# Softmax weights of two edge layers written to a PSUM bank as well, and read there by the product

### What does this kernel compute?

```python
def _L0_gnn_ref(x, src, dst, W_src, b_src, W_dst, b_dst, attn):
    ...
    e = feat_src[s_idx] + feat_dst[d_idx]
    e = jnp.where(e > 0, e, NEG_SLOPE * e)
    score = jnp.einsum('ehd,hd->eh', e, attn)
    smax = jax.ops.segment_max(score, d_idx, num_segments=N)
    es = jnp.exp(score - smax[d_idx])
    denom = jax.ops.segment_sum(es, d_idx, num_segments=N)
    alpha = es / denom[d_idx]
    msg = alpha[:, :, None] * feat_src[s_idx]
    out = jax.ops.segment_sum(msg, d_idx, num_segments=N)
    out = jax.nn.relu(out)
    return out.reshape(N, H * D)
```

### What was edited?

Both softmax stages get one PSUM tile `wx` (one bank). ScalarE computes the exponentials of a chunk twice: first into `wx`, slot by slot with the heads innermost, and then, as before, into columns 128 to 131 of the rows, where the sums of line 1126 take them. The product of line 1101 reads the weights from `wx`; its other operand and its output are the rows in SBUF as before. It waits for three activations of the chunk instead of two.

```diff
@@ edge_phase
             scp = [ph.ps(f"scp{z}", [P, 512]) for z in range(2)]
+            wx = ph.ps("wx", [P, 512])
...
-                    v.wait_ge(exp_done, c1 * 2)
+                    v.wait_ge(exp_done, c1 * 3)
                     ch.step(v.tensor_tensor(rq[:, :, 0:D].rearrange("p j (h c) -> p j h c", h=HEADS), rq[:, :, 0:D].rearrange("p j (h c) -> p j h c", h=HEADS),
-                                            bc_last(rq[:, :, 128:132], HDIM), ALU.mult))
+                                            bc_last(wx[:, 0:JC * HEADS].rearrange("p (j h) -> p j h", h=HEADS), HDIM), ALU.mult))
...
                         act.wait_ge(exp_arg, n + 1)
+                        act.activation(wx[:, 0:JC * HEADS].rearrange("p (j h) -> p h j", h=HEADS), df[:, :, 0:JC], ACT.Exp).then_inc(exp_done, 1)
                         act.activation(R[q][:, :, 128:132].rearrange("p j h -> p h j"), df[:, :, 0:JC], ACT.Exp).then_inc(exp_done, 1)
                         act.activation(rc[:, :].unsqueeze(2), df[:, :, JC:JC + 1], ACT.Exp).then_inc(exp_done, 1)
```

### Where does the old version spend its time?

The page is one execution under the profiler, slowest core; times in us unless marked ns, Lnnn a source line. Parts: engine busy times, 40 slices in busy tenths (PEclk is TensorE's granted clock), DMA queues, the critical chain, the costliest instruction groups (busy, mean ns, idle before and its releaser), DMA issues. The chain is left out here.

```text
span 11371.2 us, 101250 instructions
## 1 busy us (share of the span) xinstructions
PE 5469.1 (48%) x25095; PEld 4417.6 (39%) x25095; DVE 6116.0 (54%) x14809; ACT 2311.7 (20%) x3979; POOL 8105.1 (71%) x7075
## 2 busy tenths in 40 slices
PE   3025555555256555555552277777674333333320
PEld 2025555555245444444442244444343333333320
DVE  7837777777565445445442745455443344444446
ACT  2001111111133233233231133333332100000002
POOL 0577777777568888888888077777774577777774
PEclk7557777777555555555555555566656555555555
DMA  6735554555245555555554534344331233333332
GB/s 256 287 128 175 173 177 167 170 175 177 79 106 97 92 84 86 93 84 85 94 84 45 185 113 130 119 125 124 122 117 50 68 105 111 105 111 105 111 104 66
DMA packets 599284, 1388.89 MB, mean 122 GB/s; under 512 B 172180, under 2 KB 427414, under 8 KB 548358
## 3 DMA queue, kind: packets, MB, share of 16 engines
q0 software_dynamic: 401696, 474.45, 22.7%
q1 hardware_dynamic: 189198, 805.66, 20.3%
q10 hardware_dynamic: 8064, 105.98, 2.3%
HBM read 750.29 MB, written 635.28 MB: 122 GB/s over the span
## 5 line engine op out<-in xcount | busy, mean ns | idle before, releaser
L1027 POOL DMA_INDIRECT e_row<-tab,e_sidx x3136 | 3142.9, 1002 | 1233.9 <-issue 955.1
L1340 POOL DMA_INDIRECT by_src<-e_sums,e_to x1568 | 2498.7, 1594 | 531.7 <-issue 415.2
L1027 POOL DMA_INDIRECT e_row<-tab0s,e_sidx x1568 | 1674.9, 1068 | 479.1 <-issue 477.7
L1126 DVE SCALAR_TENSOR_TENSOR e_row<-e_row,e_kb 128x132 f32<-128x132 f32 (+1 forms) x4536 | 1617.7, 357 | 162.3
L1187 PE MATMUL e_eT<-ident,e_row 128*128 128x128 f32 x3136 | 712.0, 313 | 1394.0 <-DMA e_row<-tab0s,e_sidx 1394.0
L1213 PE MATMUL e_scp<-wet,e_eft 16*128 16x4 f32 x3136 | 677.5, 350 | 1448.0 <-DMA e_eft<-in_edge_attr_T 1448.0
L1471 PE MATMUL e_sps<-e_f,e_same 128*128 128x128 f32 x3136 | 764.9, 426 | 1141.7 <-issue 1094.0
L1213 PEld LDWEIGHTS e_scp<-wet,e_eft 16*128 16x128 f32 x3136 | 672.8, 328 | 1452.8 <-issue 748.1
L1471 PEld LDWEIGHTS e_sps<-e_f,e_same 128*128 128x128 f32 x3136 | 702.1, 329 | 1183.6 <-issue 1120.6
L880 DVE SCALAR_TENSOR_TENSOR e_f<-e_f,e_kb 128x132 f32<-128x132 f32 x3024 | 1079.2, 357 | 108.7
L1187 PEld LDWEIGHTS e_eT<-ident,e_row 128*128 128x128 f32 x3136 | 552.0, 221 | 1397.9 <-issue 1397.9
(11 more groups left out here) (279 smaller groups left out, 8007.2 us busy)
## 6 DMA issues: line engine op xcount, KB each, us to landing
rows<-e_row SPq DMA_DIRECT2D x112, 1904.0 KB
e_f<-spread SPq DMA_DIRECT2D x112, 1848.0 KB, 7.6
spread<-zero_rows ACTq DMA_DIRECT2D x56, 1848.0 KB
rows<-e_row SPq DMA_DIRECT2D x56, 1792.0 KB
e_attr<-in_edge_attr_T SPq DMA_DIRECT2D x56, 896.0 KB, 11.2
e_row<-tab,e_sidx POOLq DMA_INDIRECT x3136
by_src<-e_zero SPq DMA_DIRECT2D x98, 480.0 KB
n_part<-by_src SPq DMA_DIRECT2D x98, 448.0 KB, 5.9
```

The costliest lines, as they stand in the source:

```text
L1027: pool.indirect_dma_start(R[q][:, j, 0:GC], None, table, bass.IndirectOffsetOnAxis(ap=sidx[q][:, j:j + 1], axis=0)).then_inc(rows_in[q], 16)
L1126: ch.link(v.scalar_tensor_tensor(out=rq[:, j, 0:SUM], in0=prev, scalar=kb[q][:, j:j + 1], in1=rq[:, j, 0:SUM], op0=ALU.mult, op1=ALU.add))
L1340: pool.indirect_dma_start(k.by_src[j % SUMS], bass.IndirectOffsetOnAxis(ap=to[q][:, j:j + 1], axis=0), sums[q][:, j, :], None, compute_op= ...
```

### How long did it take before?

| | |
|---|---|
| time, median of 3 runs | 11363.92 us (11343.08 to 11364.77) |
| span of the profiled execution | 11371.2 us |
| TensorE matmuls busy | 5469.1 us (48%) |
| VectorE (DVE) busy | 6116.0 us (54%) |
| ScalarE (ACT) busy | 2311.7 us (20%) |
| GpSimd (POOL) busy | 8105.1 us (71%) |

### What happened to the run time?

New time over old: 0.9708, so faster.

| kernel | time, median (range) | ratio to before, 95% interval |
|---|---|---|
| before | 11364.35 us (11343.08 to 11370.38, 4 runs) | |
| with the change | 11032.88 us (11021.49 to 11038.86, 4 runs) | 0.9708 [0.9694, 0.9722] |

The change made the kernel 331.5 us (2.9%) faster; the range of the prediction was 11010 to 11120 us.

A forecast was written before the change was run, and what follows sets the result against it. GpSimd's queue of gather issues was taken to pace both softmax stages. Of 365 us of stalls about 40 stay, so 11364 - 325 = 11039 us; predicted 11040 us, range 11010 to 11120 us.

The forecast's parts named there:

- The size of the stalls: GpSimd gathers, both softmax stages: 365 us above 0.944 us per instruction are stalls, 325 us of them removable, 2.9 us per chunk.
- The 40 us: Softmax stages: estimated part of the 365 us of GpSimd stalls put down to shorter VectorE instructions, which stay.
- The gain of 325 us: Both softmax stages: stall time that weights in PSUM should remove, 2.9 us for each of 112 chunks.
- The step to the end: Layers 0 and 3: about 35 us of issues per chunk still exceed VectorE's work, so nearly the whole gain reaches the end.
- the extra exponential: ScalarE, each chunk: one added 128x112 exponential, roughly 0.4 us, some 45 us in all, delaying VectorE inside its slack, not GpSimd.
- The product's own time: VectorE's product of rows and weights: stays near 3.9 us, one element per step whatever the memory.
- The way to the other side: Softmax stages: product still holds GpSimd up, extra exponential lengthens chunks where VectorE paces; up to 11409 us; 3% chance of slower.

### Why was the prediction right?

**The cause of the gain is that the product no longer stalls GpSimd's gather issues.** GpSimd issues 28 gathers per chunk one after the other, 0.944 us each and 0.30 us apart, and this queue sets the pace of both softmax stages. Before the change, 110 of the 3136 gathers of the two stages took 3.63 to 4.62 us (median 3.75) and none of the others over 1.2 us: one for each chunk whose product of rows and weights, 3.89 us on VectorE, still had gathers beside it, and none for the last chunk of either stage. With the weights in PSUM, no gather took over 1.14 us, and the gathers of layers 0 and 3 together went from 3324.9 us (1674.9 and 1650.0) to 3002.2 us (1508.2 and 1494.0), 322.7 us less. The time fell by 331.5 us. What shows the cause is a kernel that makes the same copy of the weights in the same layout and with the same waits, but in SBUF: it took 11373.54 us, 1.0018 times the kernel before [1.0008, 1.0028], with the long gathers back (the kernel before took 11351.67 us beside it).

The Trainium skill states this rule in "SBUF — State Buffer", section "Who interferes with whom": a VectorE instruction with two SBUF inputs contends with a GpSimd instruction that reads SBUF, and one with at most one SBUF input, outside the modes that use two ports, does not. The runs agree, for gathers whose indices lie in SBUF: 4.13 us for the gather under the product with its copy in SBUF, 0.94 us under the same product with the copy in PSUM. The same section tells of a probe in which `tensor_tensor` instructions did not stall a DMA; here a product of that kind held the issue of a gather, and for such gathers the measurement decides.

**The size of the stalls held.** The prediction took all gather time above 0.944 us apiece, 365 us, and left 40 us of it to shorter VectorE instructions that stay. What stayed was 1508.2 + 1494.0 - 3136 x 0.944 = 42 us. The 40 us had been put down without a working, but they were put down to the right thing: in the trace after the change some 39 of the 42 us lie on gathers that met the short two-operand instructions that add the rows up (line 1126 of the kernel before) or spread the destination rows (line 880). The gain of 325 us, 2.9 us per chunk, came out as 3.0 us per chunk in layer 0 (167 us) and 2.8 us in layer 3 (156 us). That the time forecast, 11039 us, met the measured one within 7 us is in part luck: runs of one and the same kernel before lie 27 us apart.

**The step to the end held: VectorE's time is off the path.** The prediction said that GpSimd's issues would still set the pace, so that the whole gain reaches the end, and that the extra exponential (about 0.4 us per chunk, 45 us in all) would fall into VectorE's slack. It took 0.27 us and delayed the product by 0.2 us per chunk. A far larger load was free too: with the product done twice from PSUM, 436 us more on VectorE, the kernel took 11041.64 us, and VectorE's wait for rows in layer 3 fell by 3.85 us per chunk. Layer 0 had less slack, 4.4 us per chunk, and the doubled product used it up. With the product done twice from SBUF, the same added work cost 299 us, for it held a second gather in each chunk.

**The product's own time held.** It took 3.89 us whether its weights came from SBUF or PSUM, so nothing of the gain is a faster VectorE.

**The way to the other side did not come.** The prediction's main doubt was that a product with one operand in SBUF might still hold GpSimd up: its only evidence against that was layer 2, where instructions with one PSUM operand left the gathers alone, but at 0.26 us each, too short to prove anything of one of 3.9 us. What layer 2 showed did carry over: beside the 3.89 us product with its weights in PSUM the gathers took 0.94 us.

**What stays open** is what the rest of the kernel adds. The profiled executions lie 337.7 us apart, and the gathers of the two softmax stages account for 323 us. Layer 2, whose code is unchanged, ran from its first gather to the end of its last sum in 2039.4 us after 2064.4 us before, 25 us less, and everything else together took about 10 us more. In the other profiled kernels layer 2 took 2034.1 to 2048.4 us, so it differs from run to run, and the kernel before lies above them all; what sets it wasn't tried.

### What carries over to other kernels?

Where GpSimd's gather issues pace a stage, look for single issues that are several times the median and lay VectorE's long instructions over them. An instruction with two SBUF operands that ends shortly before the long issue does is the likely cause. Each time it meets an issue it costs about what is left of its own length, however much slack VectorE has.

There were two remedies here. One operand in PSUM gave 2.9%, for one extra exponential of 0.27 us on ScalarE, which had little to do in these stages. The instruction cut into pieces of 0.69 us gave 0.9731 times the kernel before, with no extra tile and no extra work on ScalarE, though how little was left may hang on how the pieces fell against the gathers. An instruction's length on its own engine is the wrong price: the same 3.9 us cost about 2.7 us per chunk with both operands in SBUF and next to nothing with one in PSUM.

### What did the runs show of the hardware?

- A held gather issue ended 0.81 to 0.82 us after the product that held it, in all 110 of the kernel before and all 110 of the one with the copy in SBUF, whether it had started 0.09 us or 1.14 us after the product. As an undisturbed one takes 0.94 us, the point at which it is held seems to lie some 0.12 us behind its start; that is worked out, not seen.
- A gather issue already under way when the product began was hardly lengthened, if at all: in the kernel with the copy in SBUF, 95 had started 0.10 to 0.92 us ahead of a product, and none of them took over 0.96 us.
- VectorE instructions of 0.69 us with two SBUF operands, back to back, let GpSimd in between: 4.39 us of them cost the gathers about 0.16 us per chunk more than the product with PSUM weights. A piece that started together with a gather took 0.72 to 0.73 us, where most of the others took 0.68 us.
- ScalarE wrote the 128x112 exponentials in 0.27 us to PSUM and in 0.40 us to the SBUF copy of the same layout.
